# A graph and feed-forward kernel: the first expert stage by chunks, with the normalisations, projection and destination terms of a chunk among the products of the next

**Profile.** One profiled execution on the slowest core, in us unless ns is written; L12 is line 12 of the kernel. 1 busy time (PEld: TensorE's weight loads), 2 busy tenths in 40 slices (PEclk: granted clock), 3 DMA queues, 4 the chain that ended last, 5 costly groups with the idle time before them and its releaser, 6 DMA issues.

```text
span 2287.2 us, 28382 instructions
## 1 busy us (share of the span) xinstructions
PE 1523.4 (67%) x7534; PEld 987.4 (43%) x7535; DVE 1088.3 (48%) x2638; ACT 520.6 (23%) x1123; POOL 689.9 (30%) x803
## 2 busy tenths in 40 slices
PE   1457777789999799916136766766776542199960
PEld 1423333356666566615113333333333332199950
DVE  5698989954414631181324444444453753022223
ACT  0234544510000222202012323323232010033310
POOL 5000000023334000003756666666610703500026
PEclk8678988999999799967567787877798755599985
DMA  8000000000020010001433333333310011366644
GB/s 262 10 0 0 0 0 0 0 1 1 5 64 1 6 44 0 1 5 50 119 86 90 92 94 88 94 92 90 93 30 19 0 56 57 112 208 208 211 151 127
DMA packets 98564, 146.80 MB, mean 64 GB/s; under 512 B 15536, under 2 KB 66513, under 8 KB 98324
## 3 DMA queue, kind: packets, MB, share of 16 engines
q0 software_dynamic: 26528, 69.57, 10.9%
q1 hardware_dynamic: 56692, 46.45, 6.8%
q10 hardware_dynamic: 15232, 29.36, 3.5%
HBM read 116.56 MB, written 28.76 MB: 64 GB/s over the span
## 4 chain that ended last, share of the span: by engine, by line
PE 56%; issue 13%; DVE 9%; another core or an unknown queue 7%; POOL 6%; ACT 5%; ACTq 2%; DMA 1%; DVEq 0%; SPq 0%; POOLq 0%
PE ps L1181 11%; PE ps L1043 9%; PE ps L996 5%; PE ps L1262 5%; PE ps L1276 4%; PE ps L1109 4%; PE ps L1098 4%; PE ps L1180 4%; PE ps L993 3%; POOL xs L738 2%; POOL mem L747 2%; ACT mem L793 2%; POOL mem L721 1%; ACT mem L856 1%
## 5 line engine op out<-in xcount | busy, mean ns | idle before, releaser
L721 POOL DMA_INDIRECT mem<-table,mem x391 | 373.3, 955 | 204.0 <-issue 104.0
L1181 PE MATMUL ps<-mem 128*128 x832 | 345.0, 507 | 1.1 <-issue 1.1
L688 POOL TENSOR_SCALAR mem<-mem 128x128 f32<-128x128 f32 x156 | 105.4, 690 | 581.2 <-ACT mem L795 418.3
L1180 PE MATMUL ps<-mem 128*128 128x264 bf16 x416 | 135.1, 325 | 190.2 <-issue 104.8
L856 ACT ACTIVATE mem<-ps x416 | 163.1, 392 | 409.3 <-PE ps L1181 254.1
L996 PE MATMUL ps<-mem 128*128 128x400 bf16 x816 | 230.6, 368 | 0.0
L1043 PE MATMUL ps<-mem 128*128 128x384 bf16 x1300 | 224.6, 328 | 4.4 <-DMA mem<-L_gnn_b_dram 3.5
L993 PE MATMUL ps<-mem 128*128 128x400 bf16 x408 | 151.6, 372 | 113.9 <-DVE mem L1441 42.6
L793 ACT ACTIVATE mem<-ps x204 | 170.8, 837 | 205.2 <-PE ps L996 177.0
L1441 DVE TENSOR_SCALAR mem<-mem 128x400 bf16<-128x400 f16 x816 | 208.1, 320 | 0.0
L1180 PEld LDWEIGHTS ps<-mem 128*128 128x128 bf16 x416 | 41.9, 101 | 335.7 <-issue 328.3
(11 more groups left out here) (399 smaller groups left out, 2040.4 us busy)
## 6 DMA issues: line engine op xcount, KB each, us to landing
mem<-L_ffn_W_dram ACTq DMA_DIRECT2D x56, 512.0 KB, 4.2
xs<-mem SPq DMA_DIRECT2D x2, 3584.0 KB
mem<-xs SPq DMA_DIRECT2D x56, 128.0 KB, 3.2
ys<-mem SPq DMA_DIRECT2D x56, 128.0 KB, 2.3
mem<-table,mem POOLq DMA_INDIRECT x395
mem<-x_dram SPq DMA_DIRECT2D x8, 640.0 KB, 7.4
mem<-L_ffn_W_dram SPq DMA_DIRECT2D x4, 1024.0 KB, 6.7
table<-mem SPq DMA_DIRECT2D x6, 528.0 KB
```

Source lines behind the costliest of these rows:

```text
L721: pool.indirect_dma_start(ring[:, t % RING, :], None, table3[:, :], bass.IndirectOffsetOnAxis(ap=IDX[:, t:t + 1], axis=0)).then_inc(row_in ...
L1180: pe.matmul(flat[:, bass.ds(clear, ROW)], zeroG[:, 0:P], zeroG[:, :], start=True, stop=False, skip_group_check=True)
L1181: pe.matmul(flat[:, bass.ds(bank, ROW)], OH[:, q % 2, s, :], ringW[:, bass.ds(slot, ROW)], start=False, stop=False, skip_group_check=True) ...
```

**Starting point.**

| | us |
|---|---|
| median of 3 runs | 2288.78 |
| lowest, highest | 2283.93, 2289.79 |
| the profiled execution | 2288.93 |
| its span in the trace | 2287.2 |
| PE busy in the span | 1523.4 |
| DVE busy | 1088.3 |
| POOL busy | 689.9 |
| ACT busy | 520.6 |

**Reference program.**

```python
x = x + _L0_gnn_ref(_layernorm(x), ...)            # graph convolution
x = x + _L0_ffn_ref(_layernorm(x)[None], ...)[0]   # two of eight experts
x = x + _L1_gnn_ref(_layernorm(x), edge_index, ...)  # graph attention
x = x + _L1_ffn_ref(_layernorm(x)[None], ...)[0]   # routed experts
```

```python
h = jax.nn.gelu(jnp.einsum('nd,edf->enf', xf, W1) + b1[:, None, :], approximate=False)
y = jnp.einsum('enf,efd->end', h, W2) + b2[:, None, :]
out = jnp.einsum('ne,end->nd', w_dense, y).reshape(B, S, D)
out = _layer_norm(out + x, gamma, beta)
```

**Change tried.** A unit is now `c, k = divmod(u, 2)`: both experts of a chunk follow each other. The groups of the first products use two PSUM banks in turn (0 and 1) instead of four. The freed banks 2 and 3 take the transposes of a chunk (`turn`) and its projected rows, block by block (`project_rows`). From unit 4 on, PE does one of the two behind each unit's first products: `turn` of chunk u // 2 - 2 at even units, `project_rows` of it at odd ones. Chunks 5 and 6 follow behind the last unit.

DVE takes a chunk at a time from the second products of both experts to `XN`: additions, statistics, scaling, gamma, sum, statistics, scaling. ACT has for each chunk two square roots (`deviations`), behind the GELUs of the odd unit u = 2c + 3, two copies of transposes (`take_xt`) and the copies of the projected rows, now one block each (`take_h3`). The columns for the terms are made ahead of all chunks; the attention weights have a place of their own and are loaded right after the experts' weights. SP and POOL wait for the blocks of a chunk as before, with `h3_ready` counted in blocks.

```diff
-        WA = shared[:, 0:512].rearrange("p (a b) -> p a b", a=2)
-        attbc = shared[:, 512:1024].rearrange("p (a b) -> p a b", a=2)
...
+        attbc = sb("attbc", [P, 2, D])
+        WA = sb("WA", [P, 2, D], at=ohAt)
...
-            sp.wait_ge(y_ps, UN + 2)
...
             for c in range(len(CH)):
-                pool.wait_ge(h3_ready, c + 1)
+                pool.wait_ge(h3_ready, C0[c] + CH[c])
...
+            def take_h3(c):
+                for b in range(C0[c], C0[c] + CH[c]):
+                    act.wait_ge(h3_ps, b + 1)
+                    act.activation(H[:, b, :], ps[:, 2 + (b - C0[c]) % 2, 0:ROW], ACT.Copy).then_inc(h3_ready, 1)
+
+            def take_xt(c):
+                act.wait_ge(tr2_ready, c + 1)
+                for k in range(2):
+                    act.activation(XT[:, k, C0[c] * P:(C0[c] + CH[c]) * P], ps[:, 2 + k, 0:CH[c] * P], ACT.Copy).then_inc(xt2_ready, 1)
+
+            def deviations(c):
+                bs = slice(C0[c], C0[c] + CH[c])
+                for n in range(2):
+                    act.wait_ge(var2_ready, 2 * c + n + 1)
+                    act.activation(rstd[:, bs], mv[:, bs, 1], ACT.Sqrt, bias=eps[:, 0:1]).then_inc(std2_ready, 1)
...
+            for u in range(UN):
+                c, k = divmod(u, 2)
+                n = CH[c] * P
+                if u >= 2:
+                    act.wait_ge(y_ps, u - 1)
+                for f in range(FC):
+                    act.wait_ge(h_ps, u * FC + f + 1)
+                    b = k * FC + f
+                    act.activation(HT[:, u % 2, f, 0:n], ps[:, f % 2, 0:n], ACT.Gelu, bias=biasT[:, b:b + 1]).then_inc(h_ready, 1)
+                if u >= 4:
+                    (take_h3 if k else take_xt)(u // 2 - 2)
+                if u >= 3 and k:
+                    deviations(u // 2 - 1)
+            for c in range(len(CH) - 2, len(CH)):
+                if c == len(CH) - 1:
+                    deviations(c)
+                take_xt(c)
+                take_h3(c)
...
+            def turn(c):
+                pe.wait_ge(ln2_ready, c + 1)
+                if c:
+                    pe.wait_ge(h3_ready, C0[c])
+                for k in range(2):
                     for b in range(CH[c]):
...
+            for u in range(UN):
+                first(u)
+                if u >= 4:
+                    (project_rows if u % 2 else turn)(u // 2 - 2)
+                if u:
+                    second(u - 1)
+            second(UN - 1)
+            for c in range(len(CH) - 2, len(CH)):
+                turn(c)
+                project_rows(c)
...
+            for c in range(len(CH)):
+                blocks = range(C0[c], C0[c] + CH[c])
+                for k in range(2):
+                    dve.wait_ge(y_ps, 2 * c + k + 1)
...
+                scales(HN, blocks, 2 * c + 1)
+                for b in blocks:
+                    ch.mark(dve.tensor_scalar(HN[:, b, :], HN[:, b, :], mv[:, b, 0:1], rstd[:, b:b + 1], ALU.subtract, ALU.mult))
+                dve.wait_ge(dve_op, ch.value())
+                bs = slice(C0[c], C0[c] + CH[c])
+                ch.link(dve.tensor_tensor(HN[:, bs, :], HN[:, bs, :], gambc[:, :].unsqueeze(1).broadcast_to([P, CH[c], D]), ALU.mult))
+                ch.link(dve.tensor_tensor(X[:, bs, :], X[:, bs, :], HN[:, bs, :], ALU.add))
+                scales(X, blocks, 2 * c + 2)
```

More of the change, by code:

```diff
@@ L440, in build @@
         wg_ready = sem("wg_ready")
+        var2_ready = sem("var2_ready")
+        std2_ready = sem("std2_ready")
+        ln2_ready = sem("ln2_ready")
+        tr2_ready = sem("tr2_ready")
+        xt2_ready = sem("xt2_ready")
         h3_ps = sem("h3_ps")
@@ new lines, in first @@
+            def first(u):
+                c, k = divmod(u, 2)
+                if c == 0:
+                    pe.wait_ge(w_ready[k], 32)
+                for f in range(FC):
+                    i = u * FC + f
+                    if i >= 2:
+                        pe.wait_ge(h_ready, i - 1)
+                    for j in range(2):
+                        ins = pe.matmul(ps[:, f % 2, 0:CH[c] * P], W1E[:, k, j, f * P:(f + 1) * P], XT[:, j, C0[c] * P:(C0[c] + CH[c]) * P],
+                                        start=(j == 0), stop=(j == 1))
+                    ins.then_inc(h_ps, 1)
@@ new lines, in second @@
+            def second(u):
+                c, k = divmod(u, 2)
+                pe.wait_ge(h_ready, (u + 1) * FC)
+                if u == 1:
+                    pe.wait_ge(target_ready, 1)
+                if u >= 2:
+                    pe.wait_ge(y_taken, u - 1)
+                for b in range(CH[c]):
+                    o = (4 + 2 * (u % 2)) * 512 + b * D
+                    for f in range(FC):
+                        ins = pe.matmul(flat[:, o:o + D], HT[:, u % 2, f, b * P:(b + 1) * P], W2E[:, k, f, :], start=(f == 0), stop=(f == FC - 1))
+                ins.then_inc(y_ps, 1)
@@ new lines, in turn, with project_rows @@
+            def turn(c):
[3 more added lines that the diff above has]
+                for k in range(2):
+                    for b in range(CH[c]):
+                        ins = pe.transpose(ps[:, 2 + k, b * P:(b + 1) * P], XN[:, C0[c] + b, k * P:(k + 1) * P], ident[:, :])
+                ins.then_inc(tr2_ready, 1)
+            def project_rows(c):
+                pe.wait_ge(xt2_ready, 2 * c + 2)
+                pe.wait_ge(wg_ready, 1)
+                for b in range(CH[c]):
+                    if b >= 2:
+                        pe.wait_ge(h3_ready, C0[c] + b - 1)
+                    for k in range(2):
+                        ins = pe.matmul(ps[:, 2 + b % 2, 0:ROW], XT[:, k, (C0[c] + b) * P:(C0[c] + b + 1) * P], WG[:, k, :], start=(k == 0), stop=(k == 1))
+                    ins.then_inc(h3_ps, 1)
@@ L1664, in _, with scales @@
             dve.nop().then_inc(wg_ready, 1)
-            dve.wait_ge(h3_ready, len(CH))
+            def scales(source, blocks, n):
+                for b in blocks:
+                    ch.mark(dve.bn_stats(stats[:, b, :], source[:, b, :]))
+                dve.wait_ge(dve_op, ch.value())
+                for b in blocks:
+                    ins = dve.bn_aggr(mv[:, b, :], stats[:, b, :])
+                    if b < blocks[-1]:
+                        ch.mark(ins)
+                ins.then_inc(var2_ready, 1)
+                bs = slice(blocks[0], blocks[-1] + 1)
+                dve.wait_ge(std2_ready, n)
+                ch.link(dve.reciprocal(rstd[:, bs], rstd[:, bs]))
```

126 lines of the change are left out of this document (25 added, 101 removed).

**Outcome.** New time over old: 0.9752, so faster.

The changed kernel took 2230.76 us (median of 4 runs, 2229.80 to 2234.15), the kernel before, beside it on the same chip, 2288.62. The ratio is 0.9752, with a 95% interval of 0.9737 to 0.9768: by the ratio 56.8 us less, by the medians 57.9. The profiled execution took 2231.03 us for a span of 2229.3, so 57.9 us of the span of before (2287.2) are gone.

What follows compares the result with a forecast made beforehand. POOL's first gather, at 1091.77, was taken to bound the rest. Products ending at 1007.5 (980.66 + 5.1 + 17.8 + 4), then the tail, put it at 1033.6, 58.2 us earlier: 2288.9 - 58.2 = 2231 us, range 2218 to 2261.

Steps and rivals of the forecast that it cites:

- Work among the products: PE's transposes and projections of chunks 0 to 4 between the experts' products: 5.1 and 17.8 us, together 22.9.
- Stalls: PE waiting among the products for GELUs delayed by ACT's roots and table loads: sum 4 us, some 2.3 at unit 12.
- at full clock until about 1007: Sign in the changed kernel's profile: PE at full clock, without a gap over 3 us, until about 1007.
- The tail: Behind the last product: chunk 5's normalisation, transposes and projection end at 1024.4, chunk 6's at 1031.0, PE at the lower clock.
- The last write: Last table write, 128 KB to HBM, releases the first gather: 2.3 us plus 0.3 for the issue, to 1033.6.
- The held signals: Unknown pieces of 4.99 and 12.26 us ahead of ACT's copies of projected rows counted as gone, 17.25 us.
- (a): Rival: POOL's terms and DVE block each other, roots 5.06 us later, +25, 2256 us; shares 0.26 with (b), table switches.
- The table switches: Rule against: a drain of about 1.38 us beside each ACT table load, some 15 us, 2246; shares 0.26 with (a), (b).
- (b): Rival: held signals return once, in chunk 5, 2231 + 17 = 2248 us; shares 0.26 with (a) and table switches.
- (c): Rival: POOL's terms hold back PE's signals in every chunk, 12.26 us for seven chunks, +86, 2317 us; chance 0.04.
- (d): Rival: something in the gather stage that doesn't move sets its pace, earlier start worth nothing, 2289 us; chance 0.04.
- (e): Rival: more gain, clock still up in the tail and no stalls, 2222 us; chance 0.06 with below.

Runs made afterwards that it cites:

- the second measurement: The changed kernel measured once more, unedited, beside other kernels on the same chip; 2225.54 us, ratio 0.9749 to the kernel before.
- a_no_root: Changed kernel without ACT's square roots in this stage, VectorE taking (1 + v) / 2 instead; 2218.27 us, ratio 0.9718 to the kernel before.
- a_best: Changed kernel with chunk 4's transposes and projection behind the last products and terms of chunks 5 and 6 issued block by block; 2214.24 us, ratio 0.9698.
- a_norm_only: Changed kernel with normalisations left beside the products but all seven chunks' transposes and projections behind the last product; 2233.91 us, ratio 0.9762.
- b_terms_landed: Kernel before, with POOL waiting behind each chunk's four terms until they have landed; 2289.12 us, ratio 1.0024.
- b_writes_late: Kernel before, with SP waiting for all seven chunks' projected rows before its first table write; 2296.22 us, ratio 1.0028.
- a_terms_mid: Changed kernel with POOL waiting for the first four chunks' rows, so 16 terms run back to back; 2231.57 us, ratio 0.9771 to the kernel before.
- a_terms_burst: Changed kernel with POOL waiting for the first five chunks' rows before its first term, a burst of 24 terms; 2240.48 us, ratio 0.9802.
- a_defer4: Changed kernel with chunk 4's transposes and projection moved behind the last products, ACT's roots of chunks 5 and 6 between copies; 2218.40 us, ratio 0.9712.

**Why the prediction was right, point by point.**

**Size and place.** 2231 was forecast and 2230.76 measured; the first gather at 1033.6, and it came at 1033.8. The prediction read the bound rightly: what ends at the first gather sets the time, and everything gained ahead of it stays.

**Work among the products.** Transposes and projections took their forecast time (3.58 a projection on the chain, 3.56 forecast). Stalls came to 3.9 us for the units named (four of 0.40, one of 2.31) against 4; taking the roots away gave 4.9. The last product ended at 1008.97 though PE began 0.6 us earlier than before (804.68 against 805.29): 2.1 later than the sum. About 1.5 of that is the clock: behind the stall of 2.31 us eight matmuls took 2.08 and the transposes 1.71, at a granted clock of 0.50 to 0.55, where the second measurement has 1.16 and 1.04 at 1.00; from the stall's end to the second products it is 3.41 us against 1.87. Another 0.4 is the stall at 810.52. The prediction had neither: "at full clock until about 1007" was one of its signs, and it did not come true.

**The tail.** From the first table load to chunk 5's transposes it took 9.60 us (1005.96 to 1015.56), where 9.6 was worked out; the transposes 1.97 (1.9), the copies 1.09 (1.1), chunk 6 from its first root's release to the end of its copy 6.6 (3.25 + 3.3). The projection at the lower clock was over-sized: 6.07 us against the 6.85 of the earlier trace rows, since the clock rose partway (granted 0.50 in its first 3 us and 0.74 in the next 3). The last write was over-sized too: 1.74 us and 0.26 for the release, against the 2.3 and 0.3 of the earlier trace rows. These 1.4 us make up for the late products: the hit to a few tenths is partly chance.

**The held signals.** Here the reason given was wrong. "Neither piece has a cause in the program that is still there": the cause, terms issued without pause beside PE's work, is still there, and a longer burst brings holds of 5 us back. What removed it is that the change hands POOL four terms at a time with 14 us and more between (1.7 ahead of the single last one). The size was off too: the pieces hold 12.3 us of avoidable time, not 17.25. That didn't hurt the sum, which rebuilt the stretch from work alone.

**The rivals.** (a) fell: 1.23 us for a two-operand DVE instruction beside terms; the term waits in its place, up to 0.9 us, which cost nothing. The table switches fell with a_no_root. (b) and (c) didn't occur, but their mechanism does from some length of burst on, so the chance that I gave them rested on the right row, the copies on time up to 1064.74, for the wrong reason: those came within the first ten terms. (d) fell with the span, and with a_best. (e) was half there: the clock was down in the tail, and when real work keeps it up, that and the shorter chain give 11 us more.

**What I took for a gain and wasn't.** The prediction's sum charges PE 22.9 us for projections among the products and saves as much behind. a_norm_only shows the two to cancel: from their start its products take 22.9 us less, and its first gather comes no earlier.

**What to carry to other kernels.**

Find the one event that the rest of the program hangs on, here the first gather, and rebuild the stretch up to it from rows: work moved under a full engine counts only if it is not that engine's own work. In a tail of small dependent steps, the order on the engine that takes part in all of them (here ACT's copies and roots), and what the idle engine could do meanwhile, were worth up to 11 us here (a_best). Where an "unknown" piece stands beside an engine that issues indirect DMAs back to back, break the issue into short groups, or move it, and look again; pauses put in for that alone took their gain back (b_terms_landed).

**What the runs showed of the hardware.**

- Indirect DMAs issued by POOL without pause hold back the signals of PE's matmuls. Copies of projected rows came 2.5 and 12.3 us late in before and 3.3 and 12.5 in b_writes_late, a GELU 5.0 and an addition on DVE 5.4 us late in a_terms_mid. With groups of four and pauses from 1.4 us on none came late (b_terms_landed, a_norm_only). The first late signal stood behind some 10 terms in before, 8 in a_terms_mid (a copy at 990.15, 0.9 us late) and 20 in a_terms_burst, in which PE had few matmuls. Not every held signal waits for the end of the burst (1070.80 in before), but in before, b_writes_late and a_terms_mid the last one came 2.5 to 3.3 us after it. What is counted, the terms under way or PE's signals, or whether the pause or the landing frees it, stays open: no run separates them. The rows' gathers are such a burst of 391, and ACT waits of that kind stand in the gather stage of the changed kernel too; its length in the profiled runs went from 574.0 to 586.2 us. That the hold is behind this spread is a guess.
- A POOL indirect DMA that lies almost wholly beside DVE's instructions with two SBUF operands of 128x1024 takes longer: 1.16 to 1.88 us in place of 0.96, in each run that has one (1.16 in a_no_root, 1.60 in a_terms_mid, 1.88 and 1.26 in the changed kernel). DVE's instruction keeps its 1.23.
- PE's granted clock can fall to the lower level in short gaps, but the length of the gap alone does not settle it. After 2.66 us of idle, eight transposes took 1.97 us at 0.50 (a_no_root), as long as after 6.60. After 2.31 us it was 0.50 in the first measurement of the changed kernel and 1.00 in the second. After 1.18 us one projection of a_norm_only ran at 0.68, the others there and those of a_defer4 at 1.00.
- A change of ACT's table costs its load of 1.28 us and nothing more that the rows show, and the load runs ahead of the wait of the activation that needs it: in before the root's load stood at 972.45 and its root at 991.30.
